# Testing for all-zero tokens with ScalarE's accumulator, placing the result by small transfers, and loading batch 2 ahead of w2

## The chip, the core and the metric

The kernel runs on one core of a Trainium2 chip, in one launch. The metric is the device time of that launch in microseconds (us). The core has a matrix engine (TensorE, PE in the rows; its weight loads are PEld), a vector engine (VectorE, DVE), an activation engine (ScalarE, ACT), GpSimd (POOL) and SyncE (SP), which here only issues transfers. ScalarE issues a few transfers too. On-chip memory has 128 partitions; PSUM is where TensorE writes.

## The reference

Eight sequences of 256 tokens with 256 features go through two layers. In the first, a condition vector `q` of the sequence is appended to each token, unless the token's features sum to exactly zero; then two directions of a 16-head attention over the first 20 tokens follow, with a mask and a bias from 11 integer labels:

```python
row_zero = v.sum(-1) == 0
q_exp = jnp.where(row_zero[..., None], 0.0, q[:, None, :])
self_feat = jnp.concatenate([v, q_exp], axis=-1) @ W_self.T + b_self
output = self_feat
for d in range(2):
    A = (adj_f if d == 0 else jnp.swapaxes(adj_f, 1, 2))[:, :, :20, :]
    output = output + _gat_attention(self_feat, A.sum(-1), A @ w_bias + b_bias, ...)
x = v + jax.nn.relu(output)
```

The second layer is a diagonal complex scan along the tokens (S5) between two modulated layer norms, and an MLP with GELU (256 to 1024 to 256); its modulations come from the same condition vector.

```python
mod = t @ Wm + bm
a_y = _s5(_ln(y) * (1 + scale_a) + shift_a, ...)
y = y + gate_a * a_y
y_mod = (_ln(y) * (1 + scale_c) + shift_c) * (1 + scale_ff) + shift_ff
return y + gate_ff * (jax.nn.gelu(y_mod @ W1 + b1) @ W2 + b2)
```

## The kernel before

Every engine has a program of its own, written out by hand as a list of steps; semaphores join them. A product in full precision is three products of split halves (`x_h`, `x_l` and so on: lines 924 to 926). Three batches are in work at a time. Four **turns**, `turn(un, ua, ub, uc)`, make the middle of the run: attention of batch `ua`, S5 of `ub`, MLP of `uc`, and first steps for `un`. Ahead of them stands a **ramp** in which weights arrive and batches 0 to 2 start, written out step by step, and behind them a **tail**.

The steps that the change touches, of batch u:

- `rowsums(u)` (line 941): TensorE multiplies the tokens' halves with ones, four products, so that PSUM has each token's sum in every row. VectorE's `nonzero(u)` (1358) compares with zero, multiplies with a column of `C_BSEL` that is 1 in rows u and 32 + u, and writes `nz` (64 rows of 256 tokens).
- `features(u)` is 12 products with `wself`, and `condition_part(u)` (961) adds the condition's part: `qw` times `nz`, with waits on `nz`. Then come ScalarE's copies of the features (`sf_h`, 683), `queries` (12 products for each direction), `scores`, softmax on VectorE, ScalarE and GpSimd (`probabilities`, 503), `prob_transposes` (1021), ScalarE's `transposed` (`pT`, 708), `attend` (1050), and VectorE's `residual` (1411), which needs the tokens `x` in row form.
- `vbd` (498) is GpSimd's block form of the values, made from `vo_rows`, which come back by transfers from a copy `vo` in memory.
- In the MLP, `mlp_up(u, q)` feeds ScalarE's `gelus(u, q)` (741, 744), which feed `mlp_down(u, q)`; `keep_y2` (757) is a copy that `result` adds at the end.

SyncE issues nearly all transfers from one list, in order, and waits in that order:

```python
load_xT(1)
sp.dma_start(late[:], dram["wmod"]).then_inc(s_wmod, 16)
load_x(0)
load_adj(1)
copies_of_values(0)
```

`wmod`, the weights of the modulations, is 2 MB. `w1` and `w2` are 1 MB each and are issued together. `x` has one buffer, so `load_x(u)` waits until `residual(u - 1)` has read it.

## Time and profile before

| what | value |
|---|---|
| median of three runs | 270.61 us (268.66 to 270.73) |
| the profiled execution | 267.07 us |
| its span, first to last instruction | 265.2 us |
| granted TensorE clock, mean | 0.987 |
| busy: PE, DVE, ACT, POOL | 242.2, 201.6, 169.1, 106.0 us |

The profiled execution is 3.5 us below the median and has 1.9 us around its span. Rows of a timeline give the start in us from the span's start, the length, the engine and the line; a bracket says how long the engine was idle just before and what ended that. The granted clock is a share of full speed.

### The profile page before, as it was taken

How to read it: one execution, taken by the hardware profiler on the slowest of the kernel's cores; microseconds unless marked ns; L12 is line 12 of the kernel's file. 1: busy time of each engine (PE TensorE's matmuls, PEld its weight loads, DVE VectorE, ACT ScalarE, POOL GpSimd, SP SyncE). 2: the span in 40 equal slices, each digit the busy share in tenths (PEclk: the TensorE clock that was granted, in tenths of full speed). 3: DMA queues.
4: the chain of work that ended last, by engine and by line, in shares of the span. 5: the costliest groups of instructions: out<-in, count | busy, mean ns of one | idle time of the engine just before them, and what ended most of it. 6: DMA issues, size and time to landing. Idle time of an engine off the chain costs nothing.

```text
span 265.2 us, 5136 instructions
## 1 busy us (share of the span) xinstructions
PE 242.2 (91%) x1854; PEld 228.4 (86%) x1854; DVE 201.6 (76%) x430; ACT 169.1 (64%) x314; POOL 106.0 (40%) x178
## 2 busy tenths in 40 slices
PE   2879989577899999999999999999999999898894
PEld 1668888556699999999999999999999999798793
DVE  0688958897879968996899679967996799667331
ACT  1256537451597668776877687768777757573571
POOL 5776480566313740464046414641464404311000
PEclk9999999959999999999999999999999999999999
DMA  7988295323422032222422142213300200010101
GB/s 208 402 296 313 43 315 157 104 50 83 117 51 67 20 103 68 64 58 67 110 43 72 58 117 44 71 44 121 86 1 8 75 0 1 2 40 2 41 2 40
DMA packets 21979, 23.65 MB, mean 89 GB/s; under 512 B 12657, under 2 KB 17266, under 8 KB 21570
## 3 DMA queue, kind: packets, MB, share of 16 engines
q1 hardware_dynamic: 20992, 22.34, 28.4%
q10 hardware_dynamic: 962, 0.98, 1.4%
q8 instruction: 15, 0.25, 0.4%
q14 instruction: 10, 0.08, 0.1%
HBM read 18.30 MB, written 4.72 MB: 87 GB/s over the span
## 4 chain that ended last, share of the span: by engine, by line
PE 65%; DVE 11%; ACT 7%; DMA 5%; SPq 5%; POOL 4%; issue 3%; ACTq 0%; DVEq 0%
PE ps L924 12%; PE ps L925 12%; PE ps L926 12%; PE ps L1050 6%; PE ps L1008 5%; DMA xT<-in_xT 3%; PE ps L1021 3%; PE ps L1063 3%; SPq L365 2%; PE ps L1072 2%; PE ps L1080 2%; DMA const<-in_const 2%; PE ps L1128 2%; PE ps L1006 1%; PE ps L941 1%
## 5 line engine op out<-in xcount | busy, mean ns | idle before, releaser
L924 PE MATMUL ps<-gl_h,w_h 128*128 128x256 f32 x128 | 38.5, 300 | 0.7 <-DVE gl_l L1475 0.7
L924 PE MATMUL ps<-m_h,w_h 128*128 128x256 f32 x128 | 37.0, 289 | 0.0
L741 ACT ACTIVATE late<-ps,small 128x256 f32<-128x256 f32 x64 | 26.9, 473 | 14.9 <-PE ps L926 14.9
L926 PE MATMUL ps<-gl_h,w_l 128*128 128x256 f32 x128 | 36.2, 283 | 0.0
L925 PE MATMUL ps<-gl_l,w_h 128*128 128x256 f32 x128 | 36.1, 282 | 0.0
L926 PE MATMUL ps<-m_h,w_l 128*128 128x256 f32 x128 | 35.7, 279 | 0.0
L925 PE MATMUL ps<-m_l,w_h 128*128 128x256 f32 x128 | 35.7, 279 | 0.0
L503 POOL TENSOR_TENSOR soft<-soft,srec 128x640 f32<-128x640 f32 x16 | 21.7, 1356 | 18.9 <-DVE srec L1404 18.9
L1475 DVE TENSOR_TENSOR gl_l<-late,gl_h 128x512 fp32r<-128x512 f32 x32 | 22.5, 706 | 6.2 <-ACT gl_h L744 6.1
L924 PEld LDWEIGHTS ps<-gl_h,w_h 128*128 128x128 f32 x128 | 24.4, 190 | 1.9 <-issue 1.1
L925 PEld LDWEIGHTS ps<-gl_l,w_h 128*128 128x128 f32 x128 | 24.4, 191 | 0.1
L926 PEld LDWEIGHTS ps<-gl_h,w_l 128*128 128x128 f32 x128 | 24.4, 190 | 0.0
L924 PEld LDWEIGHTS ps<-m_h,w_h 128*128 128x128 f32 x128 | 24.1, 188 | 0.1
L925 PEld LDWEIGHTS ps<-m_l,w_h 128*128 128x128 f32 x128 | 24.1, 188 | 0.0
L926 PEld LDWEIGHTS ps<-m_h,w_l 128*128 128x128 f32 x128 | 24.0, 188 | 0.0
L473 POOL TENSOR_TENSOR x_l<-xT,x_h 128x512 fp32r<-128x512 f32 x6 | 7.8, 1295 | 38.3 <-ACT x_h L672 38.3
L1008 PE MATMUL ps<-kbd,qT 128*128 128x160 f32 x128 | 22.2, 299 | 0.0
L708 ACT ACTIVATE pT<-ps 128x640 f32<-128x640 f32 x16 | 11.3, 704 | 16.2 <-PE ps L1021 16.1
L704 ACT ACTIVATE soft<-soft 128x640 f32<-128x640 f32 x16 | 11.9, 741 | 14.7 <-DVE soft L1396 14.7
L744 ACT ACTIVATE gl_h<-late 128x512 fp32r<-128x512 f32 x32 | 20.3, 633 | 1.0
L1050 PE MATMUL ps<-vbd,pT 128*128 128x112 f32 (+1 forms) x160 | 20.3, 282 | 0.4 <-ACT pT L708 0.4
L1050 PEld LDWEIGHTS ps<-vbd,pT 128*128 128x128 f32 x160 | 19.4, 198 | 1.0 <-ACT pT L708 0.6
(206 smaller groups left out, 712.8 us busy)
## 6 DMA issues: line engine op xcount, KB each, us to landing
adj<-in_adj SPq DMA_DIRECT2D x8, 440.0 KB, 3.6
vo<-label_values SPq DMA_DIRECT2D x8, 320.0 KB
xT<-in_xT SPq DMA_DIRECT2D x8, 256.0 KB, 2.8
late<-in_wmod SPq DMA_DIRECT2D x1, 2048.0 KB, 9.2
x<-in_x SPq DMA_DIRECT2D x8, 256.0 KB, 3.6
stage<-in_w SPq DMA_DIRECT2D x2, 1024.0 KB, 6.3
out<-res SPq DMA_DIRECT2D x8, 256.0 KB, 3.3
vo_rows<-vo SPq DMA_DIRECT2D x32, 56.0 KB, 2.0
```

What stands on the lines that cost most here:

```text
L503: pool.tensor_tensor(soft[:, t], soft[:, t], srec[:, t].unsqueeze(2).broadcast_to([P, D * H, M]), ALU.mult).then_inc(probs_ready, 1)
L704: act.activation(soft[:, t], soft[:, t], ACT.Exp).then_inc(exped, 1)
L708: act.activation(pT[:, t], ps[:, PROB:PROB + 2].rearrange("p b n -> p (b n)")[:, 0:NC * P], ACT.Copy)\
L741: act.activation(gl[:, k], bank((PROB, B7)[q % 2], 2, N)[:, k % 2], ACT.Gelu_apprx_tanh, bias=b12[:, k:k + 1]).then_inc(gelu_s, 1)
L744: act.activation(gl_h[:, 2 * q:2 * q + 2], gl[:, 2 * q:2 * q + 2], ACT.Copy).then_inc(gl_hs, 1)
L924: pe.matmul(out, wh, xh, start=first, stop=False, skip_group_check=True)
L925: pe.matmul(out, wh, xl, start=False, stop=False, skip_group_check=True)
L926: return pe.matmul(out, wl, xh, start=False, stop=last, skip_group_check=True)
L1008: last = pe.matmul(out[:, k * HB * M:(k + 1) * HB * M], qT[:, d, k, rows_t], kbd[:, u % 2, d, k].rearrange("p h m -> p (h m)"), start=Fals ...
L1021: last = pe.transpose(ps[:, PROB + c // 4, c % 4 * P:(c % 4 + 1) * P], soft[:, t].rearrange("p h m -> p (h m)")[:, c * P:(c + 1) * P], ident)
L1050: last = pe.matmul(out, pT[:, t, c * P:(c + 1) * P], values, start=False, stop=t == NT - 1 and c == NC - 1, skip_group_check=True)
L1475: dve.tensor_tensor(gl_l[:, two], gl[:, two], f32(gl_h[:, two]), ALU.subtract).then_inc(gl_ls, 1)
```

## The change

ScalarE reads the tokens in row form, 128 tokens at a time, with an activation whose accumulator gives the sum of each row (`token_sums`, two instructions). VectorE compares the 128 x 2 sums with zero (`nonzero`). Since the result is a column and a row is needed, SyncE places it by four transfers inside on-chip memory, each of 128 elements of 4 bytes, into rows u and 32 + u (`nonzero_row`). `nz` has a slot for each batch, whose constant rows are copied once by VectorE (`bias_slots`, 128 x 1792). `x` gets two buffers, and its loads move up. `rowsums` goes. Of the transfers in the ramp, `w1` and `w2` are issued apart, with batch 2's `xT` ahead of `w1` and batch 1's values and row between the two; the steps of all engines are put in a new order.

```diff
             def load_x(u):
-                waited(sp, y_ready, u)
-                sp.dma_start(x[:], ...).then_inc(s_x, 16)
+                waited(sp, y_ready, u - 1)
+                sp.dma_start(x[:, u % 2], ...).then_inc(s_x[u % 2], 16)
+
+            def nonzero_row(u):
+                sp.wait_ge(nz_slots, 1)
+                sp.wait_ge(nzc_ready, u + 1)
+                for row in (u, 32 + u):
+                    for t in range(NT):
+                        sp.dma_start(f32(nz[row:row + 1, u, t * P:(t + 1) * P]), nzc[:, u % 2, t:t + 1])\
+                            .then_inc(nz_ready[u % 2], 16)
...
+            def token_sums(u):
+                act.wait_ge(s_x[u % 2], 16 * (u // 2 + 1))
+                waited(act, nzc_ready, u - 1)
+                waited(act, x_summed, NT * u)
+                for t in range(NT):
+                    act.activation(summed_x[:, t], x[:, u % 2, t], ACT.Copy, accum_out=xsum[:, u % 2, t:t + 1])\
+                        .then_inc(x_summed, 1)
...
             def condition_part(u):
-                pe.wait_ge(nz_ready, u + 1)
+                pe.wait_ge(nz_ready[u % 2], 32 * NT * (u // 2 + 1))
...
             def nonzero(u):
-                dve.wait_ge(row_sums, u + 1)
-                dve.tensor_scalar(nz[0:64], ps[0:64, sums_bank(u), 0:N], 0.0, const[0:64, bass.ds(u + C_BSEL, 1)],
-                                  ALU.not_equal, ALU.mult).then_inc(nz_ready, 1)
+                dve.wait_ge(x_summed, NT * (u + 1))
...
+                dve.tensor_scalar(nzc[:, u % 2], xsum[:, u % 2], 0.0, None, ALU.not_equal).then_inc(nzc_ready, 1)
...
             def result(u):
                 dve.wait_ge(fft_ready, u + 1)
+                dve.wait_ge(y2_copied, u + 1)
...
             def turn(un, ua, ub, uc):
-                rowsums(ua)
                 mlp_up(uc, 0)
                 features(ua)
                 condition_part(ua)
...
             condition_rows()
             key_sums()
             key_features()
-            rowsums(0)
-            features(0)
-            condition_part(0)
             keys(0)
             keys(1)
             values(0)
+            features(0)
+            condition_part(0)
+            modulations(0, NMOD // 4)
+            values(1)
             queries(0, 0)
```

In VectorE's turn `nonzero(un)` now stands behind `label_counts(un)`, and `label_biases(ua)` ahead of the first `gelu_low`. In the ramp VectorE has `scan(0)` between `sums(1, 0)` and `sums(1, 1)`, and `label_biases(2)` behind `mlp_low(0)`; GpSimd has `probabilities(1, 1)` directly behind `probabilities(1, 0)`, where it had `take_gate(0)`, a quarter of `w2` and `x_parts(2)` between them. On TensorE `condition_part(1)` moves behind the second `prob_transposes` of batch 0.

ScalarE, the middle of a turn, from the GELUs of quarter 2 to the copies of the transposed probabilities. Before:

```order
L741 ACTIVATE late<-ps,small 128x256 x2
L744 ACTIVATE gl_h<-late 128x512
L672 ACTIVATE x_h<-xT 128x512
L704 ACT_TABLE_LOAD
L704 ACTIVATE soft<-soft 128x640 x2
L741 ACT_TABLE_LOAD
L741 ACTIVATE late<-ps,small 128x256 x2
L744 ACTIVATE gl_h<-late 128x512
L708 ACTIVATE pT<-ps 128x640 x2
```

After:

```order
L690 ACTIVATE x_h<-xT 128x512
L768 ACTIVATE late<-ps,small 128x256 x2
L771 ACTIVATE gl_h<-late 128x512
L731 ACT_TABLE_LOAD
L731 ACTIVATE soft<-soft 128x640 x2
L698 ACTIVATE summed_x,xsum<-x 128x256 x2
L784 ACTIVATE y_kept<-late 128x512
L768 ACT_TABLE_LOAD
L768 ACTIVATE late<-ps,small 128x256 x2
L771 ACTIVATE gl_h<-late 128x512
L735 ACTIVATE pT<-ps 128x640 x2
```

The sums of the next batch's tokens and the copy `y_kept` now stand between the softmax and the last GELUs, ahead of `pT`.

SyncE, the transfers around `wmod` (its tile is `late`). Before:

```order
L348 DMA xT<-in_xT 128x512
L406 DMA late<-in_wmod 128x4096
L357 DMA x<-in_x 128x2x256
L353 DMA adj<-in_adj 128x880
L382 DMA vo<-label_values 20x8x512
L365 DMA kbd<-kh 16x4x20 x8
```

After:

```order
L352 DMA xT<-in_xT 128x512
L420 DMA late<-in_wmod 128x4096
L369 DMA nz<-nzc 1x128x1 x4
L361 DMA x<-in_x 128x2x256
L357 DMA adj<-in_adj 128x880
L395 DMA vo<-label_values 20x8x512
L378 DMA kbd<-kh 16x4x20 x8
```

The four transfers of batch 0's row stand directly behind `wmod`, and the `x` behind them is batch 1's.

SyncE, the transfers around `w1` and `w2` (tile `stage`). Before:

```order
L393 DMA stage<-in_w 128x2048 x2
L382 DMA vo<-label_values 20x8x512
L348 DMA xT<-in_xT 128x512
L375 DMA vo_rows<-vo 128x112 x2
L375 DMA vo_rows<-vo 128x64 x2
L375 DMA vo_rows<-vo 128x112 x2
L353 DMA adj<-in_adj 128x880
```

After:

```order
L352 DMA xT<-in_xT 128x512
L406 DMA stage<-in_w 128x2048
L395 DMA vo<-label_values 20x8x512
L388 DMA vo_rows<-vo 128x112 x2
L388 DMA vo_rows<-vo 128x64 x2
L388 DMA vo_rows<-vo 128x112 x2
L369 DMA nz<-nzc 1x128x1 x4
L357 DMA adj<-in_adj 128x880
L406 DMA stage<-in_w 128x2048
```

Batch 2's `xT` and `adj` now come ahead of `w2`, and batch 1's row is issued behind its `vo_rows`.

## Rows read from the trace of the kernel before

**Rows 1.** Windows: length, PE, PEld, DVE, ACT, POOL busy (x count), clock, DMA.
```profile
125.00:155.00 30.00, 30.00 (x249) 29.70 (x249) 24.56 (x56) 22.84 (x42) 12.19 (x17) 1.00 0.34 93
```

**Rows 2.** Timeline of TensorE, one turn: start, length, line, operation, [idle before].
```profile
123.68 0.28 PE L924 MATMUL ps<-m_h,w_h 128*128 128x256 f32 x1
...
126.46 0.40 PE L961 MATMUL ps<-nz,qw 128*128 128x256 f32 x2
...
144.19 0.71 PE L1021 MATMUL ps<-const,soft 128*128 128x128 f32 x5
...
149.74 0.36 PE L941 MATMUL ps<-x_h,ones_r 128*128 128x256 f32 x1
...
150.29 0.28 PE L924 MATMUL ps<-m_h,w_h 128*128 128x256 f32 x1
```

**Rows 3.** Timeline of TensorE in the ramp.
```profile
15.15 0.40 PE L961 MATMUL ps<-nz,qw 128*128 128x256 f32 x2
...
19.56 1.92 PE L1219 MATMUL ps<-stage,skv 128*80 128x512 f32 x4 [1.84 <-ACT kh L802]
...
21.18 0.41 PE L924 MATMUL ps<-sf_h,wq_h 128*128 128x256 f32 x1
...
24.11 1.85 PE L1169 MATMUL ps<-condT,late 128*128 128x8 f32 x16
...
27.64 0.46 PE L1006 MATMUL ps<-rep_r,addT 128*128 128x320 f32 x1
...
39.87 0.77 PE L1021 MATMUL ps<-const,soft 128*128 128x128 f32 x5
...
47.36 0.39 PE L1006 MATMUL ps<-rep_r,addT 128*128 128x320 f32 x1 [1.02 <-ACT addT L700]
...
67.12 0.38 PE L924 MATMUL ps<-x_h,wself_h 128*128 128x256 f32 x1
...
97.08 0.28 PE L924 MATMUL ps<-m_h,w_h 128*128 128x256 f32 x1
```

**Rows 4.** Transfers issued from 12 to 27 us: KB, us to landing.
```profile
x<-in_x SPq DMA_DIRECT2D x1, 256.0 KB, 9.7
```

**Rows 5.** Timeline of SyncE's issues in the ramp.
```profile
13.91 0.43 SPq L357 DMA_DIRECT2D x<-in_x  x1
...
33.59 0.56 SPq L382 DMA_DIRECT2D vo<-label_values  x1
...
42.10 2.70 SPq L375 DMA_DIRECT2D vo_rows<-vo  x6
```

**Rows 6.** Transfers of the whole run, SyncE's smallest kind.
```profile
kbd<-kh SPq DMA_DIRECT2D x56, 5.0 KB, 1.9
```

**Rows 7.** Timeline of VectorE and GpSimd in the ramp.
```profile
33.05 0.35 DVE L1404 RECIPROCAL srec<-ssum 128x32 f32<-128x32 f32 x1
...
34.27 1.21 POOL L498 TENSOR_TENSOR vbd<-vo_rows,const 128x576 f32<-128x576 f32 x1 [4.03 <-DMA vo_rows<-vo]
...
55.42 0.42 DVE L1436 TENSOR_TENSOR bu<-ps,rot 128x256 f32<-128x256 f32 x1 [0.18 <-PE ps L1072]
...
59.33 0.42 DVE L1451 TENSOR_TENSOR late<-bu 128x256 f32<-128x256 f32 x1
...
62.08 1.27 POOL L503 TENSOR_TENSOR soft<-soft,srec 128x640 f32<-128x640 f32 x1
```

**Rows 8.** Timeline of ScalarE in the turn.
```profile
127.45 0.63 ACT L757 ACTIVATE y_kept<-late 128x512 f32<-128x512 f32 x1
...
128.75 1.02 ACT L716 ACTIVATE uT<-ps,cur_a 128x256 f32<-128x256 f32 x2 [0.67 <-PE ps L1063]
...
142.96 0.71 ACT L708 ACTIVATE pT<-ps 128x640 f32<-128x640 f32 x1 [0.21 <-PE ps L1021]
```

**Rows 9.** Timeline of VectorE in the turn.
```profile
144.71 1.04 DVE L1367 TENSOR_REDUCE count<-adj 128x80 f32<-128x880 int32 x1
...
149.32 0.43 DVE L1470 TENSOR_TENSOR m_l<-mt,m_h 128x256 fp32r<-128x256 f32 x1 [0.42 <-ACT mt L727]
```

More of the change, by code:

```diff
@@ L913, in _ @@
             gelus(7, 1)
-            keep_y2(7)
             gelus(7, 2)
@@ L917, in _ @@
             mlp_output(7)
+            keep_y2(7)
         @block.tensor
@@ L936, in rowsums @@
                     pe.wait_ge(vo_copied, B // GB)
-                if u >= 2:
-                    pe.wait_ge(shifted_s, NT * u)
-                for k in range(KT):
-                    for part in (x_h, x_l):
-                        last = pe.matmul(bank(sums_bank(u), N), ones_r[:], part[:, k], start=k == 0 and part is x_h,
-                                         stop=k == KT - 1 and part is x_l)
-                last.then_inc(row_sums, 1)
-            def features(u):
-                if u == 1:
-                    pe.wait_ge(nz_ready, u + 1)
                 if u >= 2:
@@ L1311, in _ @@
             queries(7, 1)
-            mlp_up(5, 3)
+            mlp_up(5, 2)
             scores(7, 0)
@@ L1316, in _ @@
             mlp_down(5, 0, 7)
-            mlp_down(5, 1, 7)
+            mlp_up(5, 3)
             own_features(7)
```

321 lines of the change are left out of this document (167 added, 154 removed).

## The prediction

> **What bounds the kernel now.** I read the page's busy shares first, then the windows, then the timelines. The page has TensorE busy for 242.2 us of the span of 265.2; the window over the middle of the run shows it busy without a gap, 30.00 of 30.00 us, with VectorE at 24.56 and ScalarE at 22.84 [rows 1]. So in the turns, of which one takes 150.29 - 123.68 = 26.61 us [rows 2], only work taken off TensorE, or a new wait put on it, can show. The ramp is another matter: there TensorE waits on one chain of copies, softmax steps and transfers after another, as the brackets and the gaps between the rows show [rows 3], and the first turn starts only at 97.08. I therefore split the change at these marks of the ramp: `scores(0, 0)` at 27.64, `scores(1, 0)` at 47.36, `features(2)` at 67.12, the first turn's `mlp_up` at 97.08 [rows 3]; then four turns, then the tail. All sums are made against the profiled 267.07 us; the median of the runs is 3.54 above it, and I add that at the end.
>
> **Part 1: the ramp up to scores(0, 0).** Batch 0's token row is now four transfers that stand directly behind the 2 MB of `wmod`. In the trace, the transfer in that place was `x(0)`: issued at 13.91 [rows 5], it needed 9.7 us to land [rows 4], where the eight transfers of that kind have a median of 3.6 [rows 6]. So a transfer on SyncE's queue waits for the bytes issued ahead of it. `x(0)` now goes earlier, so as many bytes are ahead of the row's end as before: the row lands near 13.91 + 9.7 = 23.6, and I take 24.0 for four small ones. Would TensorE be there before? Before, `keys` began at 15.38, behind `features` and `condition_part` (15.15) [rows 3]; without these it starts some 2.2 us earlier, so `values(0)`, which waited for the copies of the keys until 19.56 [rows 3], could start near 17.4 if ScalarE keeps up; ScalarE has the two sums more ahead of these copies (at most 1.02, below), and so I take 19.0. `values(0)` takes 21.18 - 19.56 = 1.6 and `features(0)`, half of the 24 products that run from 21.18 to 24.11, 1.5 [rows 3]: TensorE stands at `condition_part(0)` at 22.1 and waits 1.9 us. Behind it now come, in a row, the two products (0.23), a quarter of the modulations (1.85), `values(1)` (1.6), the 24 products of the queries (2.93) [rows 3], and a copy of the queries that nothing covers any more (at most 1.02, the pair of the same shape [rows 8]): 24.0 + 7.6 = 31.6, with hand-overs 32.0. Against 27.64 that is **+4.4**. If the small transfers do not queue, it is 22.1 in place of 24.0, and the term is +2.5; if four of them need 1 us more, +5.4.
>
> **Part 2: scores(0, 0) to scores(1, 0), 19.72 us before.** Gain: GpSimd's `vbd(0)` waited 4.03 us for `vo_rows` and ended at 35.48, and the normalising of the first softmax stood behind it although its sums were ready at 33.40 [rows 7]. Now `scores` come 4.4 later and `vo_rows` do not, so these 2.1 us go. Loss: batch 1's row stands behind `vo_rows(1)` on SyncE. Before, `vo(1)` was issued at 33.59 behind all of `w1` and `w2`, and `vo_rows(1)`, which wait for it, came at 42.10 [rows 5]. With one of the two megabytes moved behind and 256 KB moved ahead, I scale these 8.5 us to about 6: `vo_rows(1)` at 39.6, issued in 2.70 [rows 5], four issues more at the same 0.45 each, and a landing of 1.9, the median of the smallest transfers in the trace [rows 6]: 46.0. TensorE comes to `condition_part(1)` behind the second `prob_transposes` of batch 0, which stood 39.87 - 27.64 = 12.2 behind `scores(0, 0)` [rows 3]: 32.0 + 12.2 + 0.8 - 2.1 = 42.9, up to 43.6 if not all of the gain arrives. It waits 2.4. Together **+0.3**, between -2.1 (the row is early) and +2.
>
> **Part 3: scores(1, 0) to features(2), 19.76 us before.** The second normalising of batch 1 began at 62.08 [rows 7], held on GpSimd behind a low part of `w2` and `x_parts(2)`; the new order takes these from between. What is late next is VectorE: `sums(1, 1)` now stands behind `scan(0)`, which ran from 55.42 to 59.75 [rows 7]. Where the scan starts as before, `sums(1, 1)` ends near 60.9 and the gain is 1.2; where it starts as soon as its turn on VectorE comes, some 2 us earlier, it is 3.2. `label_biases(2)` leaves this stretch for a later one too, so I take **-3.2**, and -1.2 as the other end.
>
> **Part 4: features(2) to the first turn, 29.96 us before.** `rowsums(3)` goes (0.55, below), and some of the idle time in this stretch with the new order: **-1.0**, between 0 and -2.
>
> **Part 5: the four turns.** Removed: `rowsums`, 149.74 to 150.29 [rows 2], so -0.55 from an engine that has no gap. Added on TensorE: nothing. `mlp_up(uc, 0)`, first now, needs VectorE's last `m_l`, made late in the turn, for which `rowsums` was cover; I allow +0.1. Added on ScalarE: `token_sums`, for which I have as bounds a pair of the same shape that takes 1.02 and one copy of 128 x 640 at 0.71 [rows 8], and `keep_y2`, 0.63 [rows 8], moved from a place with slack to one ahead of the last GELUs and `pT`. This is some 1.4 us ahead of the first `pT` copy. That copy ended at 143.67 [rows 8], and the second `prob_transposes` began at 144.19 [rows 2]: a margin of 0.5. The first `exponentials` may come somewhat earlier, since `gelus(uc, 1)` were moved, so I count +0.45 and not +0.9. Sum per turn 0.0, in four turns **0.0**, between -1.8 (the margin holds) and +2.
>
> The row itself has cover in a turn: VectorE's label count ends 22.1 us into it [rows 2, 9], the test behind it is small, `adj` and four issues take some 2.3, a landing 1.9 [rows 6], so the row is there at 26.4; the next turn wants it at 26.61 + 126.46 - 123.68 = 29.4 [rows 2]. Cover 3.0 us; where that is gone, each us late is paid in full in every turn. VectorE's copies of the constant rows are made once, ahead of part 1's wait, which hides them.
>
> **Part 6: the tail.** `keep_y2(7)` now follows `mlp_output(7)`, beside TensorE's last transposes: **+0.1**, up to +0.7 if its 0.63 [rows 8] is exposed.
>
> The row in the windows speaks for moving the sums to ScalarE: it is busy 22.84 of 30 us against VectorE's 24.56 [rows 1]. The Trainium skill, ScalarE: Activation LUTs, section Rules for kernel authors, says that additions belong on VectorE and not on ScalarE, since they are faster there; by it, the part on `pT` in part 5 would go and the sum be 1.8 lower, in a kernel that this change does not make.
>
> **Sum.** 4.4 + 0.3 - 3.2 - 1.0 + 0.0 + 0.1 = +0.6: 267.7 for a profiled execution, and with 3.5 a median of **271.2**. A measurement of this kernel can tell about 1% (2.7 us) from no change.
>
> **Rival A, faster:** ScalarE's two pieces do not reach TensorE, and the small transfers do not wait for `wmod`. For it: the margin of 0.5 was measured under another order of `gelus` and could be wider; against it: `x(0)` did wait [rows 4]. It gives -1.8 in the turns and -1.9 in part 1: 267.5.
>
> **Rival B, slower:** the row is late in every turn. A 4-byte element each has no row here; the nearest is the block of keys, in short pieces, at 1.9 us [rows 6]. Cover is 3.0 us for four transfers; if each takes more than 0.75 us longer than I count, one behind the other, the row comes late. A row that comes 1 us later than that costs 1 us in each of the four turns and in the tail: 276. The Trainium skill, DMA: Bandwidth & Descriptors, section Specifications, says that transfers below 512 bytes are done by reading, changing and writing back; by it alone the row's transfers are of the slow kind, and rival B is its case here. No row shows by how much.
>
> **Rival C, slower:** the ramp does not give back what part 1 costs. TensorE's chain for batch 1 then hangs on the two rows and on the scan: part 3 at -1.2 and part 2 at +2 in place of -3.2 and +0.3, which is +3.7: 274.9. It decides from the scan's start: later than about 54.5 on the clock of before (moved by part 1) and the gain of part 3 is half gone.
>
> **Rival D:** the early load of batch 2 does nothing, since ScalarE's `tokens_high(2)` stands behind `features_high(1)`, which waits for row 1. This is in the sum and moves it by less than 1.
>
> **Chances.** Forecast 0.45, A 0.30, C 0.17, B 0.08. With A's time just past 1%, faster by over 1% has 0.30, within 1% 0.45, slower by over 1% 0.25. The range goes from 266.5, A with a little more in part 4, to 275, which takes in C and leaves out B.
>
> **What would show each step.** Part 1: TensorE idle ahead of `condition_part(0)`, with a transfer into `nz` as what ended it, and `scores(0, 0)` near 32. Part 2: the same ahead of `condition_part(1)`, near 46. Part 3: the second normalising of batch 1 directly behind the first, and about 16.5 us to `features(2)`. Part 5: a turn of 26.6 us with a gap of some 0.4 on TensorE ahead of the second `prob_transposes`, ended by `pT`; a turn of 26.1 is rival A. Rival B would show as a gap ahead of each `condition_part`. The forecast is wrong if the small transfers take another time than their neighbours, or if a wait shows up that the order does not suggest.

## The result, and the profile after

The changed kernel takes 275.42 us, median of five runs (274.91 to 276.92), against 269.40 for the kernel before on the same chip (267.03 to 270.73). The ratio is 1.0253, with a 95% interval of 1.0212 to 1.0294: slower, where no change was forecast. The forecast of 271.2 and its range up to 275.0 both lie below it. The profiled execution took 276.92 us, 9.85 more than the one of before. It is the longest of its five, as the profiled one of before was near the shortest of its own, so the profiles differ by some 4 us more than the medians; a second profile of the unedited kernel, below, shows where the larger part of these comes from. Ratios in this text leave out the executions more than 1.5% above the fastest of the same kernel, and where no ratio is given, the median of all runs stands.

The page's head: span, TensorE's busy time, and the clock in 40 slices.

```profile
span 275.1 us, 5164 instructions
...
PE 246.3 (90%) x1822; PEld 231.8 (84%) x1822; DVE 201.5 (73%) x431; ACT 175.3 (64%) x347; POOL 107.4 (39%) x178
...
PEclk9999997599799999999999999999999999999999
```

TensorE is busy 4.1 us longer although it has 32 products fewer, and slices 7, 8 and 11, between 41 and 76 us, have a clock of 0.5 to 0.7; before, one slice had 0.5, the ninth, from 53 to 60 us. The loss is in the ramp. The timeline of TensorE there, with the marks of [rows 3]:

```profile
14.35 0.50 PE L1219 MATMUL ps<-nzkv,qw 128*128 128x160 f32 x1 [1.80 <-DVE qw L1545]
...
16.75 4.61 PE L1228 MATMUL ps<-skv,stage 128*128 128x160 f32 x16 [0.62 <-ACT skv L821]
...
25.40 0.40 PE L980 MATMUL ps<-nz,qw 128*128 128x256 f32 x2
...
33.64 0.39 PE L1026 MATMUL ps<-rep_r,addT 128*128 128x320 f32 x1 [1.13 <-ACT qT L722]
...
50.34 0.80 PE L980 MATMUL ps<-nz,qw 128*128 128x256 f32 x2 [3.75 <-DMA nz<-nzc]
...
50.94 2.31 PE L1070 MATMUL ps<-vbd,pT 128*128 128x112 f32 x10
...
60.11 0.38 PE L1026 MATMUL ps<-rep_r,addT 128*128 128x320 f32 x1 [0.98 <-issue]
...
77.36 0.36 PE L956 MATMUL ps<-x_h,wself_h 128*128 128x256 f32 x1 [0.88 <-DVE y L1427]
...
105.82 0.36 PE L956 MATMUL ps<-m_h,w_h 128*128 128x256 f32 x1
```

The marks against those of before, and against the prediction's parts:

| part | stretch | before | after | difference | forecast |
|---|---|---|---|---|---|
| 1 | start to scores(0, 0) | 27.64 | 33.64 | +6.0 | +4.4 |
| 2 | to scores(1, 0) | 19.72 | 26.47 | +6.75 | +0.3 |
| 3 | to features(2) | 19.76 | 17.25 | -2.5 | -3.2 |
| 4 | to the first turn | 29.96 | 28.46 | -1.5 | -1.0 |
| 5 | four turns | 106.44 | 107.76 | +1.3 | 0.0 |
| 6 | rest of the span | 61.7 | 61.5 | -0.2 | +0.1 |

The last two lines of the table are worked out from a turn of 26.61 us [rows 2] and one of 135.70 - 108.76 = 26.94 (rows below). SyncE's issues in the ramp, which answer to [rows 5]:

```profile
25.45 4.65 SPq L378 DMA_DIRECT2D kbd<-kh  x5
...
36.70 0.37 SPq L395 DMA_DIRECT2D vo<-label_values  x1
...
43.59 2.70 SPq L388 DMA_DIRECT2D vo_rows<-vo  x6
...
46.39 2.48 SPq L369 DMA_DIRECT2D nz<-nzc  x4
```

The first block of keys is issued at 25.45, `vo(1)` at 36.70 and `vo_rows(1)` at 43.59. Batch 1's row follows, in 2.48 us for four issues, and `condition_part(1)` waits for it until 50.34, as the bracket says. The transfers' own rows, KB each and median us to landing, answer to [rows 6]:

```profile
kbd<-kh SPq DMA_DIRECT2D x56, 5.0 KB, 1.8
...
nz<-nzc SPq DMA_DIRECT2D x32, 0.5 KB, 2.4
```

A row's transfer, an element of 4 bytes at a time, takes 2.4 us to land, against 1.8 for the blocks of keys in the same run. That is slower, but not enough to come late in a turn: no `condition_part` in the turns waits.

One turn, on TensorE (two `condition_part`, and the only gap between them):

```profile
108.76 0.40 PE L980 MATMUL ps<-nz,qw 128*128 128x256 f32 x2
...
127.15 0.74 PE L1041 MATMUL ps<-const,soft 128*128 128x128 f32 x5 [0.37 <-ACT pT L735]
...
135.70 0.40 PE L980 MATMUL ps<-nz,qw 128*128 128x256 f32 x2
```

and on ScalarE ahead of that gap: token sums, `y_kept`, the table for the GELUs, and the `pT` copy.

```profile
122.18 0.40 ACT L698 ACTIVATE summed_x<-x 128x256 f32<-128x256 f32 x1
...
122.98 0.62 ACT L784 ACTIVATE y_kept<-late 128x512 f32<-128x512 f32 x1
...
123.61 1.28 ACT L768 ACT_TABLE_LOAD   x1
...
126.32 0.68 ACT L735 ACTIVATE pT<-ps 128x640 f32<-128x640 f32 x1
```

TensorE waits 0.37 us for `pT` in each turn, as part 5 had it. The chain of waits runs from the softmax through these rows, and the period is 26.94.

### The profile page after: what moved, and what is told of

Read it like the earlier page. It is cut to its first block, busy times and chain, and to the rows that moved or that the text cites. A ratio compares the mean times of both kernels' runs of the same rounds, so it can differ in the third digit from the quotient of the medians.

```text
span 275.1 us, 5164 instructions
## 1 busy us (share of the span) xinstructions
PE 246.3 (90%) x1822; PEld 231.8 (84%) x1822; DVE 201.5 (73%) x431; ACT 175.3 (64%) x347; POOL 107.4 (39%) x178
## 4 chain that ended last, share of the span: by engine, by line
PE 48%; DVE 18%; ACT 14%; SPq 6%; DMA 5%; issue 4%; POOL 2%; ACTq 0%; DVEq 0%
PE ps L956 9%; PE ps L958 8%; PE ps L957 8%; PE ps L1070 7%; SPq L378 3%; DMA vo<-label_values 3%; ACT late L768 2%; DVE soft L1412 2%; ACT L768 2%; PE ps L1083 2%; DVE smax L1410 2%; PE ps L1041 2%; PE ps L1092 2%; DMA const<-in_const 2%; SPq L388 2%
## 5 line engine op out<-in xcount | busy, mean ns | idle before, releaser
L956 PE MATMUL ps<-m_h,w_h 128*128 128x256 f32 x128 | 38.4, 300 | 0.0
L956 PE MATMUL ps<-gl_h,w_h 128*128 128x256 f32 x128 | 37.5, 293 | 0.0
L1491 DVE TENSOR_TENSOR gl_l<-late,gl_h 128x512 fp32r<-128x512 f32 x32 | 21.5, 678 | 6.3 <-ACT gl_h L771 5.9
L1070 PE MATMUL ps<-vbd,pT 128*128 128x112 f32 (+1 forms) x160 | 22.4, 300 | 0.9 <-ACT pT L735 0.9
L491 POOL TENSOR_TENSOR x_l<-xT,x_h 128x512 fp32r<-128x512 f32 x6 | 8.7, 1457 | 36.2 <-ACT x_h L690 36.2
L1070 PEld LDWEIGHTS ps<-vbd,pT 128*128 128x128 f32 x160 | 21.5, 216 | 1.4 <-issue 1.1
L956 PE MATMUL ps<-sf_h,wq_h 128*128 128x256 f32 x64 | 19.9, 310 | 1.0 <-ACT sf_h L710 0.8
L710 ACT ACTIVATE sf_h<-ps 128x512 fp32r<-128x512 f32 x8 | 4.8, 595 | 24.5 <-PE ps L980 24.5
```

The source lines that it names most:

```text
L491: pool.tensor_tensor(x_l[:], xT[:], f32(x_h[:]), ALU.subtract).then_inc(x_low, 1)
L956: pe.matmul(out, wh, xh, start=first, stop=False, skip_group_check=True)
L1070: last = pe.matmul(out, pT[:, t, c * P:(c + 1) * P], values, start=False, stop=t == NT - 1 and c == NC - 1, skip_group_check=True)
L1491: dve.tensor_tensor(gl_l[:, two], gl[:, two], f32(gl_h[:, two]), ALU.subtract).then_inc(gl_ls, 1)
```

## The experiments

Eighteen kernels were run, one of them the changed kernel itself; each was timed beside the kernel before on its chip. Ratios are to that kernel. Since the marks of the ramp move from run to run, a stage is compared by its own length: S1 is the time of `scores(0, 0)`, S2 from there to `scores(1, 0)`, S3 from there to `features(2)`. In the changed kernel these are 33.64, 26.47 and 17.25; before, 27.64, 19.72 and 19.76. The numbers of the experiments are the order in which they were put on record.

**The control (the thirteenth).** The changed kernel, unedited.

> The changed kernel itself, unedited, on the same chip as the three runs beside it. Both theories expect what it did before: scores(0, 0) between 32.5 and 34.5, scores(1, 0) near 60, features(2) near 77, turns of 26.94, some 2.5 per cent over the kernel before. How far the marks of the ramp move from run to run is what this one tells.

Ratio 1.0217 (1.0140 to 1.0293), span 271.2. S1 32.68, S2 23.44, S3 17.24, turns 26.94. TensorE around batch 1's row and VectorE's `sf_l`, which waits for what the row makes possible; then the window behind the row (columns as in [rows 1]), first here and then in the first profile of the changed kernel:

```profile
49.13 0.51 PE L980 MATMUL ps<-nz,qw 128*128 128x256 f32 x2 [3.60 <-DMA nz<-nzc]
...
49.47 1.26 PE L1070 MATMUL ps<-vbd,pT 128*128 128x112 f32 x10
...
56.12 0.38 PE L1026 MATMUL ps<-rep_r,addT 128*128 128x320 f32 x1 [0.98 <-issue]
```

```profile
50.36 0.69 DVE L1379 TENSOR_TENSOR sf_l<-ps,sf_h 128x512 fp32r<-128x512 f32 x1 [1.91 <-ACT sf_h L710]
```

```profile
50.00:55.00 5.00, 5.00 (x45) 4.93 (x43) 4.16 (x6) 3.60 (x8) 2.58 (x3) 1.00 0.87 301
```

```profile
50.00:55.00 5.00, 4.66 (x22) 4.66 (x23) 1.29 (x2) 2.12 (x4) 0.00 (x0) 0.50 0.82 303
```

The wait for the row is the same, 3.60 against 3.75. Behind it, the granted clock is 1.00 (2.4 GHz) here and 0.50 (1.2 GHz) there, and the ten products of an `attend` take 1.26 us or 2.31 (row 50.94 above). From `condition_part(1)` to `scores(1, 0)` it is 7.0 us here and 9.8 there. So 2.8 of the 6.75 us of part 2 are the clock of that execution, and 3.7 to 3.9 are the kernel's. VectorE was through with the steps ahead of `sf_l` 1.91 us before it could make it: the row's is the wait that ends last, and VectorE's list ends some 2 us sooner. S1 is +5.0 here; in the experiments below that leave the front alone it lies between +5.0 and +7.1 (32.68 to 34.69).

**Row 1 early (the first).**

```diff
             copies_of_values(1)
-            value_rows(1)
             nonzero_row(1)
+            value_rows(1)
```

> The changed kernel with one edit: SyncE issues batch 1's row between the write of vo(1) and its reading back (vo_rows(1)), while it would wait anyway. Theory W (the row's place behind vo_rows(1) is what holds condition_part(1) until 50.34): the wait of 3.75 us ahead of condition_part(1) goes, the product runs near 46.5, TensorE's clock does not fall again behind it, scores(1, 0) come near 54.5 in place of 60.11, and the run is 5 to 6 us shorter, near 270. Rival K (the late keys and VectorE's long list hold batch 1 anyway, and the row only stands in front of another wait): condition_part(1) is earlier, but queries(1) still start after 54, and the run is at most 2 us shorter.

```profile
47.30 0.48 PE L980 MATMUL ps<-nz,qw 128*128 128x256 f32 x2
```

Ratio 1.0115 (1.0064 to 1.0166). There is no wait ahead of `condition_part(1)`; S2 is 21.32, 2.1 below the control, and `sf_l` follows directly on the list ahead of it. So VectorE's list is the next wait, and it keeps the rest of the 3.60. S3 is 18.58, 1.3 above the control, and that is the clock of this execution: the softmax begins 1.7 us behind `scores(1, 0)` in both, but from 65 to 75 us the clock is 0.64 to 0.68 here and 1.00 there, and the last `attend` takes 2.14 us against 1.37. The row's place costs. Theory W had the sign and half of the size.

**No row transfers at all (the tenth)**, with `features(0)` ahead of the keys as in the fifth experiment; rows of ones come from a constant, so the zero test is without effect here.

> The fifth experiment (features(0) ahead of the keys) without the transfers of the rows: the rows of ones are written once from a constant, so the zero test has no effect on the result (the sums and the comparison are still made). Theory W with row 0 behind wmod: condition_part(0) does not wait (1.53 us in the fifth) and condition_part(1) neither (3.41), the clock stays up behind them, scores(0, 0) near 31, scores(1, 0) near 52, the run is 6 to 8 us shorter than the fifth, 267 to 269, level with the kernel before. Rival (the new order and the late values of batch 1 cost it, the row is a symptom): vo_rows(1), which then are what ends the wait, hold attend(0) or vbd(1), scores(1, 0) after 55, the run above 271.

```profile
51.22 0.44 PE L1009 MATMUL ps<-const,addn 128*128 128x128 f32 x2 [2.85 <-DVE addn L1400]
```

```profile
49.81 1.36 DVE L1400 TENSOR_TENSOR addn<-addv,addn 128x80 fp32r<-128x80 f32 x1
```

Ratio 1.0174 (1.0091 to 1.0257). No wait for a row anywhere, and yet S2 is 24.77. TensorE waits 2.85 us for VectorE's `addn` and 0.94 for ScalarE's `sf`, which stands behind VectorE's `sf_l`. The rival holds, with another wait than it named: in the changed order VectorE makes `sf_l` of batch 1 only behind the S5 and MLP parameters and the label biases. Before, it stood ahead of all these. Not all of the 24.77 is this order. The two instructions that make `addn` took 1.09 and 1.36 us here, against 0.20 and 0.24 in the control, 2.0 us more (GpSimd, below); and at a clock of 0.80 to 0.86 the way from the first product of `queries(1)` to `scores(1, 0)` took 5.6 us against 4.1. Less these 3.5, by estimate, S2 would be 21.3, as in the first.

The front shows a second thing. `condition_part(0)` runs at 23.36 without a wait, and yet `scores(0, 0)` come at 33.41 and not near 31: TensorE now waits 1.33 us for VectorE's `sf_l` of batch 0. The transfers of row 0 alone do not make the front late.

**VectorE's order of batch 1 put back, alone (the fourteenth) and with the early row (the fifteenth).** The second part of the edit is TensorE's; ScalarE's list has the same change.

```diff
             mlp_params()
-            label_biases(1)
             features_low(1)
+            label_biases(1)
...
-            additive(1)
             queries(1, 0)
             queries(1, 1)
+            additive(1)
```

> The changed kernel with batch 1's order put back as before: on VectorE features_low(1) ahead of label_biases(1), on TensorE and ScalarE additive(1) behind queries(1); the row stays behind vo_rows(1). Theory V (two waits stand side by side: the row until 50.3, and VectorE's list until 50.4, so that either edit alone shows only a part): the row holds condition_part(1) until 50 as before, but queries(1) can now start about 1.5 us behind it, and scores(1, 0) come 0 to 2 us earlier than in the control. Theory W alone (only the row): no difference.

> Both edits, batch 1's row ahead of vo_rows(1) and batch 1's order put back. Theory V: with neither wait left, sf_l is made near 48.5, queries(1) start near 49 to 50 and TensorE has no gap over 1.5 us between the second prob_transposes and scores(1, 0), which come at 53 to 54.5, 6 us earlier than in the control and 2 earlier than with the row alone; the run is 5 to 7 us shorter than the control, 268 to 270.5. Rival (the clock or the labels hold it): scores(1, 0) at 56 as with the row alone.

Alone (median 278.44): S2 26.44, as in the changed kernel's first profile, since the row holds TensorE 3.55 us as before; the clock behind it is 0.50 in both. The expectation has VectorE's list full until 50.4; in the first profile it ends at 49.55, and VectorE then waits 2.31 us for what the row holds. With the early row (ratio 1.0239, 1.0184 to 1.0293):

```profile
45.30 0.48 PE L980 MATMUL ps<-nz,qw 128*128 128x256 f32 x2
...
52.86 0.38 PE L1026 MATMUL ps<-rep_r,addT 128*128 128x320 f32 x1 [1.08 <-ACT addT L727]
```

S2 is 20.13, within 0.4 of the time before the change and 3.3 below the control, where the row alone gave 2.1: two waits did stand one behind the other, and theory V is right for this mark. But S3 is 21.91, 4.7 longer, and the run gains nothing. VectorE's timeline says why, first with both edits, then in the control:

```profile
46.88 0.69 DVE L1379 TENSOR_TENSOR sf_l<-ps,sf_h 128x512 fp32r<-128x512 f32 x1 [0.46 <-ACT sf_h L710]
...
49.63 1.32 DVE L1400 CAST addn<-addv 128x80 fp32r<-128x80 f32 x1
...
55.43 2.33 DVE L1446 TENSOR_SCALAR ln<-y,mv,rstd 128x256 f32<-128x256 f32 x2
...
57.68 0.81 DVE L1410 TENSOR_REDUCE smax<-ps 128x32 f32<-128x640 f32 x1
```

```profile
53.49 1.78 DVE L1533 TENSOR_TENSOR w_l<-stage,w_h 128x512 fp32r<-128x512 f32 x1
...
57.78 0.82 DVE L1410 TENSOR_REDUCE smax<-ps 128x32 f32<-128x640 f32 x1
```

The softmax of batch 1 begins at 57.68 and 57.78, at the same time, although its scores were there 3.3 us earlier. Between `sf_l` and there VectorE has no idle time with both edits (the window from 50 to 60 has it busy 9.9 of 10 us). It is VectorE's list that sets this stage. Some of its instructions also take far longer than their like: `addn` 1.32 us where the control has 0.20, the pair `ln` 2.33 against 0.72 (the second of the two alone 2.00), and the low part `w_l` 1.78 in the control against 0.68 here. What GpSimd does at these moments, with both edits, and in the control:

```profile
49.60 1.28 POOL L491 TENSOR_TENSOR x_l<-xT,x_h 128x512 fp32r<-128x512 f32 x1
...
55.52 2.08 POOL L498 TENSOR_TENSOR weighed<-weighed,lbias 128x880 f32<-128x880 f32 x1
```

```profile
53.43 1.29 POOL L491 TENSOR_TENSOR x_l<-xT,x_h 128x512 fp32r<-128x512 f32 x1
```

Each of the three met such an instruction of GpSimd and ended just behind it: `addn` at 49.63 + 1.32 = 50.95, with `x_l` over at 50.88; the second `ln` at 57.76, with `weighed` over at 57.60; `w_l` at 55.27, which is 0.55 behind the end of `x_l` at 54.72, about its own length. So VectorE stood still while GpSimd worked on the same memory. The Trainium skill, SBUF — State Buffer, section Who interferes with whom, has this as a lock: a VectorE instruction with two inputs there, or a cast or scalar operation in the modes that use a second port, shares a pair of ports with GpSimd, and whichever comes first keeps it for its whole instruction. The three rows agree, and `addn` has its 0.20 in the control at a moment when GpSimd runs nothing; no run took GpSimd's instruction away to prove it.

The changed kernel has three such meetings between `scores(0, 0)` and the softmax of batch 1 in its first profile, and the control has the same three: `bt` 1.34 us (1.19 in the control) in place of 0.35 before the change, `par_a` 1.21 in place of 0.19, `w_l` 1.78 in place of 0.68. In the kernel before, none of these is longer than its like. Together that is 3.1 us on VectorE's list in the first profile, and the prediction has no term for it.

```profile
44.12 1.21 DVE L1609 TENSOR_SCALAR par_a<-mod 128x16 f32<-128x16 f32 x1
```

With both edits, `addv` (0.90 in place of 0.30), `addn` and `ln` lose 0.6 + 1.1 + 1.6 = 3.3 us between 46.4 us and the softmax, where the control waits 2.35 us for other engines and loses 1.1 in `w_l`. So the softmax begins at the same time in both: what the list no longer waits, it stands still beside GpSimd. From the softmax to `features(2)` the run with both edits takes another 1.5 us longer, with a clock of 0.66 to 0.85 between 60 and 75 us where the control has 1.00; how much of this is the clock is not shown.

**The waiting time filled (the fourth).** `features(1)` computed three times.

> The changed kernel with batch 1's features computed three times instead of once ahead of condition_part(1), 24 products more, which fill most of TensorE's wait of 3.75 us there. Theory C (the clock of 0.50 from 49.5 to 56 comes from that idle stretch, and it costs as much again as the wait): the granted clock stays at 1.00 behind the wait, the two attend steps take 1.27 us each in place of 2.31, scores(1, 0) come 2 to 3 us earlier, and the run is 2 us shorter although it does more work. Rival: the clock falls anyway, since it had already been 0.50 from 42.7 to 46 with TensorE busy; the run is the same or up to 1 us longer.

Ratio 1.0161 (1.0060 to 1.0262). The clock behind the wait is 1.00, the `attend` steps take 1.27, and `condition_part(1)` to `scores(1, 0)` is 6.9 us. But the control, the eighth and the ninth have 7.0 without any filling, while the changed kernel's first profile, the fifth and the fourteenth have 9.8 to 10.0 at 0.50. And the filling itself ran at 0.60, from 45 to 50 us, with TensorE busy throughout. The fall comes in some executions and not in others, so this run does not tell. What it costs is told by all of them: some 2.8 us.

**The front put back (the second).**

```diff
-            load_x(0)
...
             load("wout")
+            load_x(0)
...
+            condition_rows()
             bias_rows()
             low_part("wself")
...
-            condition_rows()
```

> The changed kernel with its first 20 us put back: VectorE's condition_rows first, x(0) loaded behind wout and its token sums made behind own_keys. Theory K (the chain to the first keys was made late by these, and SyncE's list of values and rows hangs on the keys): keys start near 14 and at full rate, the first block of keys is issued near 22.8 in place of 25.45, batch 1's row lands 2 to 3 us earlier, and the run is 2 to 3 us shorter. Theory W alone (only the place of row 1): scores(0, 0) come earlier, but row 0, behind wmod, now holds condition_part(0) at 23.5 to 24, and the run is 1 us shorter or less.

Ratio 1.0170 (1.0087 to 1.0254). The keys start at 15.90, in place of 16.75 in the first profile and 16.06 in the control, and still take 4.46 us for 16 products; then row 0 holds `condition_part(0)` for 1.03 us until 25.61, and the clock falls to 0.63 to 0.69 from 25 to 35 us, S1 37.04. Theory K has at most 0.9 us.

**features(0) ahead of the keys (the fifth).**

```diff
             key_features()
+            features(0)
             keys(0)
             keys(1)
             values(0)
-            features(0)
```

> The changed kernel with TensorE's features(0) put back ahead of keys(0), where the kernel before has them; condition_part(0) stays where the change put it. Theory F (TensorE idles ahead of the keys and then runs them at half the rate, 0.29 us each in place of 0.146, and everything that hangs on the keys comes late): with the 12 products in the idle time the 16 key products take about 2.4 us in place of 4.6, values(0) start 1 to 2 us earlier, near 20.5, and condition_part(0) then waits for row 0 until 25 to 25.5. scores(0, 0) come within 1 us of those of the changed kernel, and the run is 0 to 2 us shorter. Rival: the keys run at the slow rate anyway (the cause is the transfers that fill memory then), values(0) no earlier.

```profile
17.86 2.34 PE L1228 MATMUL ps<-skv,stage 128*128 128x160 f32 x16
...
24.51 0.51 PE L980 MATMUL ps<-nz,qw 128*128 128x256 f32 x2 [1.53 <-DMA nz<-nzc]
```

Ratio 1.0244 (1.0175 to 1.0313). The 16 key products take 2.34 us, as before the change, in place of 4.61: behind the idle start of TensorE they had run at half the pace. The granted clock has 1.00 for both, so the rows show the pace and not its cause. `values(0)` come at 21.06, which is 1.2 us earlier than in the first profile but only 0.2 earlier than in the control, and TensorE then waits 1.53 us for row 0, which lands at 24.5. S1 is 32.69, as in the control: one cover of the row in place of another.

**Row 0 by ScalarE's queue (the seventh).** The sixth experiment (the front put back, `features(0)` ahead of the keys, row 1 early) and the same with the four transfers of row 0 issued by ScalarE.

> Three edits at once: features(0) ahead of the keys, condition_rows, x(0) and its sums as in the second experiment, and batch 1's row ahead of vo_rows(1). Theories F and W together: keys at full rate near 15, vo(0) and the blocks of keys 2 us earlier, no wait of TensorE ahead of condition_part(1), and what is left of part 1 is row 0 behind wmod: condition_part(0) waits until 25 to 25.6. The run is 5 to 7 us shorter than the changed kernel, 268 to 270. Rival (the front's waits only change places): not below 271.

> The sixth experiment with batch 0's row issued by ScalarE, on its own queue, behind the first half of the keys, so that it does not stand behind wmod on SyncE's. Theory Q (a small transfer waits for the bytes ahead of it on its own queue): the row lands 2 to 3 us after its issue, near 21, condition_part(0) does not wait, scores(0, 0) come 2 to 4 us earlier than in the sixth experiment, and the run is 2 to 3 us shorter. Rival (the memory's transfer engines are full until wmod is through, whatever the queue): the row lands at 25 as before, the run is the same; the four issues cost ScalarE 2 us ahead of the second half of the keys.

The seventh has a ratio of 1.0370 (1.0297 to 1.0443). The first of ScalarE's four issues, and what TensorE waits for:

```profile
18.58 0.53 ACTq L859 DMA_DIRECT2D nz<-nzc  x1
```

```profile
25.79 0.80 PE L985 MATMUL ps<-nz,qw 128*128 128x256 f32 x2 [1.52 <-DMA nz<-nzc]
```

Issued from 18.58 on, the row is there at 25.79. In the sixth, from SyncE behind `wmod`, it was there at 25.49, and that run had 1.0229 (1.0137 to 1.0321) and S1 36.94, with a clock of 0.64 to 0.67 from 25 to 35 us; its rival, that the front's waits only change places, holds. Theory Q falls: the other queue brought nothing. The Trainium skill, DMA: Bandwidth & Descriptors, section Issuing engines are not separate DMA queues, says that transfers share the same 16 engines whichever engine starts them; these two landings agree with it.

**Row 0 ahead of wmod**, with the front's order changed to use it, with (the seventeenth) and without (the eighteenth) VectorE's order of batch 1 put back.

```diff
+            nonzero_row(0)
             sp.dma_start(late[:], dram["wmod"]).then_inc(s_wmod, 16)
-            nonzero_row(0)
...
             condition_part(0)
-            modulations(0, NMOD // 4)
-            values(1)
             queries(0, 0)
             additive(0)
             queries(0, 1)
+            values(1)
             scores(0, 0)
-            modulations(NMOD // 4, NMOD // 2)
+            modulations(0, NMOD // 2)
```

> The sixteenth experiment with batch 0's row issued ahead of wmod, which then starts near 20 and lands near 29, and with the front's order changed to use it: condition_part(0) and queries(0) before the first modulations, batch 0's features copied ahead of the sine tables, batch 1's token sums behind the queries. Theory R (the front is late because row 0 cannot land before wmod is through, whatever the order and whatever the queue): condition_part(0) near 22 to 23, scores(0, 0) near 28 to 29 in place of 32.85, the run 2 to 4 us shorter than the sixteenth, 268 to 270. Rival L (wmod late holds the modulations and the parameters of S5 as much): scores(0, 0) near 28, but VectorE's s5_params come later than 43, and the run is within 1 us of the sixteenth.

> The same without the order of batch 1 put back, so that it stands against the twelfth (272.7). Theory R: 2 to 4 us below that, 269 to 271. If VectorE's list is full between 45 and 60 in either order, as its 4.9 of 5 us busy in the fifteenth say, this one and the seventeenth are within 1 us of each other.

```profile
22.25 0.80 PE L980 MATMUL ps<-nz,qw 128*128 128x256 f32 x2
...
34.28 0.39 PE L1026 MATMUL ps<-rep_r,addT 128*128 128x320 f32 x1 [4.23 <-ACT qT L722]
```

```profile
40.00:45.00 5.00, 5.00 (x24) 5.00 (x23) 1.16 (x2) 0.00 (x0) 1.27 (x1) 0.50 0.35 82
```

Medians of 285.28 and 282.51, far slower; the profiled executions are among the longer ones and the marks are read within one trace only. The row is no longer waited for: `condition_part(0)` runs at 22.25. But ScalarE has the sine tables and `label_float(1)` ahead of the queries in the order that I wrote, TensorE waits 4.23 us for `qT`, and from 35 to 55 us it then runs at 0.50, which makes 32 products of the modulations 6.84 us long in place of 3.63 in the sixteenth. So whether S1 would be 28 with the row early and a front that uses it stays open. In this execution, 20 us of TensorE without a gap at 0.50 stand behind the idle 4.23, which is some ten microseconds; the shortest of the four runs was 7 us shorter than this one.

**The turns.** `y_kept` put back early (the third); both pieces at the start of the turn (the eighth); `y_kept` at the start and the sums between the two `pT` copies (the ninth, whose edit is shown).

```diff
             def turn(un, ua, ub, uc):
+                keep_y2(uc)
                 features_high(ua)
...
-                token_sums(un)
-                keep_y2(uc)
                 gelus(uc, 3)
                 transposed(ua, 0)
+                token_sums(un)
                 transposed(ua, 1)
```

> The changed kernel with ScalarE's copy y_kept put back in the turns, behind the first GELUs, so that only the token sums stand ahead of the last GELUs. Theory S (the 0.37 us gap ahead of the second prob_transposes in each turn is ScalarE's 1.5 us of new work against a margin): with 0.6 us less the gap goes, a turn takes 26.4 to 26.6 us in place of 26.94, and the run is 1.3 to 2 us shorter. Rival: the gap is from the order of the GELUs or the softmax, the turn stays at 26.9.

> The changed kernel with the token sums and y_kept at the start of ScalarE's turn, where it is idle for 4 us waiting for condition_part. Theory S (ScalarE's 1.5 us stood on the chain scan, softmax, sums, last GELUs, pT, and the earlier place of y_kept ahead of the S5 input was on the same chain, which is why the third experiment gained nothing): no gap ahead of the second prob_transposes and none ahead of the S5 input, a turn of 26.3 to 26.45 us in place of 26.94, and the run is 2 to 2.5 us shorter. Rival (TensorE's products themselves are slower in the new order): the turn is 26.8 or longer without a gap.

> The changed kernel with y_kept at the start of ScalarE's turn (its inputs are ready there) and the token sums between the two pT copies, where ScalarE waited 0.92 us for TensorE. In the eighth experiment the sums at the start waited 3.9 us for x, which is loaded only once the buffer is read, so that run did not test the chain. Theory S: no gap ahead of the second prob_transposes, none of the size of 0.8 us elsewhere, a turn of 26.3 to 26.5 us in place of 26.94, the run about 2 us shorter. Rival: 26.8 or more without a gap of its own.

```profile
137.33 0.92 PE L1092 MATMUL ps<-uT,bwT 128*128 128x256 f32 x3 [0.28 <-ACT uT L743]
```

```profile
132.33 0.42 ACT L698 ACTIVATE summed_x<-x 128x256 f32<-128x256 f32 x1 [3.90 <-DMA x<-in_x]
```

```profile
108.39 0.40 PE L980 MATMUL ps<-nz,qw 128*128 128x256 f32 x2
...
134.77 0.40 PE L980 MATMUL ps<-nz,qw 128*128 128x256 f32 x2
```

With `y_kept` ahead of the S5 input (the third), the gap before the second `prob_transposes` is gone and one of 0.28 ahead of the S5 products has come; the turn is 26.95, ratio 1.0175 (1.0110 to 1.0240). That place is on the same chain: S5 input, scan, softmax, `pT`. At the start of the turn (the eighth, 1.0426, 1.0342 to 1.0509) the sums waited 3.90 us for `x`, which cannot be loaded before `residual` has read its buffer; a turn took 27.5, and I had overlooked that wait. In the places with slack (the ninth) there is no gap, and a turn takes 134.77 - 108.39 = 26.38, 0.56 less, 1.0164 (1.0091 to 1.0237). Theory S is right for the turns.

**The part on w2 alone, in the kernel before (the eleventh).**

> The kernel before with only the part on w2: batch 2's xT ahead of w1, batch 1's values and batch 2's labels between w1 and w2. Theory (this part alone is no loss, the slowdown is the row's): vo_rows(1) are issued near 38 in place of 42.1, xT(2) lands 8 us earlier, the run is the same or up to 2 us shorter. Rival (w2 late holds the low parts and the MLP of batch 0): 1 to 3 us longer.

```profile
51.02 0.60 PE L1006 MATMUL ps<-rep_r,addT 128*128 128x320 f32 x1 [4.47 <-ACT addT L700]
```

Ratio 1.0166 (1.0086 to 1.0246). S1 27.99, S2 23.03. TensorE waits 4.47 us for ScalarE's copy `addT`: in the kernel before, ScalarE has the first high part of `w2` ahead of that copy, and `w2` now lands late. The rival is right; the changed kernel's order has the copy ahead of it, so this wait is not part of its loss.

**Combinations.** `features(0)` first, row 1 early and the places of the ninth, without (the twelfth) and with (the sixteenth) VectorE's order of batch 1.

> The changed kernel with features(0) ahead of the keys, batch 1's row ahead of vo_rows(1), and ScalarE's pieces in the places of the ninth experiment. If the three theories add up: scores(0, 0) near 32.7, scores(1, 0) near 54 without a wait for the row, turns of 26.4: 5 to 8 us shorter than the changed kernel, 267.5 to 270.5, level with the kernel before. If the ramp's gains only move the waits: 271 or more.

> The fifteenth experiment with features(0) ahead of the keys and ScalarE's pieces in the places of the ninth. Theory V with S: scores(1, 0) near 53, turns of 26.38, 267 to 269.5, level with the kernel before or 1 us below it. Rival: above 271, as the combination without the order (272.7).

The twelfth: ratio 1.0055 (0.9996 to 1.0113), turns of 26.37, S1 33.61, S2 24.80. The sixteenth: 1.0144 (1.0096 to 1.0193), turns of 26.38, S1 32.85, S2 20.26, S3 21.67. The twelfth is not told apart from the kernel before; neither beats it. Its twelve runs lie between 268.53 and 275.33, and the median of all, 272.72, is 2.8 us above that of the kernel before on its chip (269.95), as with the early row alone (272.72 against 269.87); for the control it is 5.4 (274.41 against 268.97). So these moves give back about half of the loss by these medians, and more by the ratios; VectorE's order put back is worth nothing in the sum. The `addn` pair took 1.09 and 1.36 us in the twelfth, too.

## Why the prediction was wrong

**Part 2 is the step that failed**: "**+0.3**, between -2.1 (the row is early) and +2", against +6.75 in the profile and +3.7 in the control. The wait for batch 1's row was foreseen, and it came where it was expected. Its size was wrong, and so was the gain set against it.

The sum has a slip of its own: it takes the gain of 2.1 in full, and yet lets TensorE wait only from 43.6, which is the time with 1.4 of that gain. With either time, a row at 46.0, 14.0 behind `scores(0, 0)`, makes +1.0, since TensorE was past this place 12.2 + 0.8 = 13.0 behind them before. The gain was not there to be had. It was read from GpSimd's wait, but TensorE stood still for only 0.69 us between `scores(0, 0)` and the second `prob_transposes` of before:

```profile
36.86 0.74 PE L1021 MATMUL ps<-const,soft 128*128 128x128 f32 x5 [0.69 <-POOL soft L503]
```

After the change the second `prob_transposes` come 12.1 behind (45.78 - 33.64, and the same in the control), as before, with TensorE busy all the way and its clock at 0.72 from 40 to 46 us.

The row then came not 14.0 but 16.5 (control) and 16.7 behind `scores(0, 0)`. `vo(1)` was issued 3.0 behind them and not 1.6, as SyncE's list is some 3 us later than before from the first block of keys on (25.45 against 22.76, with `vo(1)` at 36.70 against 33.59); `vo_rows(1)` follow 6.8 to 6.9 later and not 6; and one issue takes 0.62 us and not 0.45. With 2.5 us for this, 1.0 for the sum and 0.3 for a longer way from the row to `scores(1, 0)`, the +3.7 of the control is accounted for. The 2.8 of the clock come on top in the other execution.

What the prediction did not have at all is the next wait. VectorE's list, with `features_low(1)` behind the label biases in the diff, is through some 2 us before the row lets it go on. So the row's wait of 3.60 could give no more than 2.1 (first), and only the order put back as well gives 3.3 (fifteenth).

**Part 1**, +4.4, measured +5.0 and +6.0. The number came near by luck. The reason given, row 0 behind `wmod`, is real but was not what ended the wait: TensorE shows none ahead of `condition_part(0)` at 25.40. It was at that place 3.3 us later than the 22.1 that I had, since the product with `qw` waited until 14.35 and the keys ran at half pace. With the keys at full pace, the row is what holds it, until 24.5 (the fifth), as forecast. Yet with no row transfers at all (the tenth) `scores(0, 0)` came no earlier than 33.41, for VectorE's list, so that the row is one wait among several here, too. That the small transfers could do without waiting, the other end of that term, is refuted for another queue as well.

**Part 3**, -3.2, measured -2.5: GpSimd's timeline has the second normalising (compare [rows 7]) so:

```profile
72.23 1.27 POOL L521 TENSOR_TENSOR soft<-soft,srec 128x640 f32<-128x640 f32 x1 [4.39 <-DVE srec L1420]
```

It is not directly behind the first, as I had it, but waits for VectorE's `srec`, and 17.25 us to `features(2)` compare with 16.5. A part of the 2.5 may be the clock, which was 0.50 from 55 to 60 us in the profile of before. What was wrong is to add this gain to part 2's without a look at the list: the fifteenth shows that S2 and S3 hang on one list of VectorE, and that what one gives the other takes.

**Part 4**, -1.0, measured -1.5, is within its bounds, and **part 6**, +0.1, measured -0.2, is 0.3 below.

**Part 5**, 0.0, measured +1.3, within its bounds. The wait, its size of 0.4 and its cause were right, as the ninth shows. The 0.55 of `rowsums` was too much: without a gap a turn takes 26.38 and not 26.06, so their removal is worth 0.23. Where the other 0.3 is spent in the new order is not shown.

**The rivals.** C gave 274.9 and came nearest in time, by the ramp as a whole. Of its mechanism, batch 1's row came true. The scan did start late, at 66.69 where 54.5 moved by part 1 is 60.5, but that is 6.6 us behind `scores(1, 0)` against 8.1 before, and part 3 lost only 0.7 of its 3.2. A fell with both halves: ScalarE's pieces reached TensorE by 0.37 us a turn, and row 0, behind `wmod`, came at 23.7 to 25.6 in the six runs in which TensorE waited for it on SyncE's queue. B did not happen: the row's cover in the turns held. D was not tested by itself. The range ended 0.4 us too low: each stage of the ramp was priced as if the ones beside it were free, and the clock as if it never fell.

## What to carry to other kernels

A ramp that waits on several chains at once has no single culprit: mend one wait, and the next, here 2 us behind it, sets the stage, so a gain is bounded by the idle time of the engine that counts and must be looked for in the next stage's length before it is counted. Two stages are compared only with the granted clock beside them. When instructions are put in a new order, it is worth looking at which of them take far longer than their like and at what GpSimd runs beside them, and every operand of the next product has to be traced to its place on the engine that makes it, not only the one that the change is about. And a piece put on an engine with idle time goes where that engine waits for others, off the chain: the same 1.5 us cost 0.5 a turn in one place and nothing in another.

## What the runs showed of the hardware

- Transfers of 128 elements of 4 bytes, inside on-chip memory, took 2.4 us each to land (median of 32) and 0.6 us each to issue. The Trainium skill, DMA: Bandwidth & Descriptors, section Specifications, has transfers below 512 bytes as read, changed and written back; the blocks of keys, 5 KB, took 1.8, but their pieces of 20 elements are below 512 bytes as well, so no row here sets the rule against larger pieces.
- While 2 MB were in flight, such a transfer took up to 5.3 us to land on a queue with nothing ahead of it (seventh).
- Two executions of the same kernel, with the same wait of 3.6 to 3.75 us on TensorE, had the clock at 1.00 and at 0.50 behind it; that alone is 2.8 us in a stage of 7.0.
- VectorE's instructions took 1.32 us in place of 0.20, 2.33 in place of 0.72, 1.78 in place of 0.68 and 1.21 in place of 0.19 where they met a GpSimd instruction of 1.27 to 2.08 us, and ended just behind it. An order of instructions thus has a price that no semaphore shows.
